# One transposing DMA for each quantized weight, and a new order of loads and of VectorE's work ahead of the first chunk

**Trace summary.** The page is one execution under the profiler, slowest core; times in us unless marked ns, Lnnn a source line. Parts: engine busy times, 40 slices in busy tenths (PEclk is TensorE's granted clock), DMA queues, the critical chain, the costliest instruction groups (busy, mean ns, idle before and its releaser), DMA issues.

```text
span 447.4 us, 7776 instructions
## 1 busy us (share of the span) xinstructions
PE 399.5 (89%) x3016; PEld 210.2 (47%) x3016; DVE 339.4 (76%) x760; ACT 182.1 (41%) x289; POOL 85.3 (19%) x92
## 2 busy tenths in 40 slices
PE   0479577499979999999999999999999999999995
PEld 0346233255544554546455454645554555344441
DVE  7879996587999959598866959896778843556564
ACT  3765457464427544023762302467322153221211
POOL 0002266001120400021220002026720000033433
PEclk9999899599999999999999999999999999999999
DMA  7969526892011133301214230111330000098662
GB/s 230 423 197 342 126 71 168 195 371 95 1 25 14 23 70 131 112 9 26 25 24 118 95 94 0 23 23 30 84 123 0 1 1 1 0 180 173 150 157 94
DMA packets 57517, 45.04 MB, mean 101 GB/s; under 512 B 41456, under 2 KB 43536, under 8 KB 56848
## 3 DMA queue, kind: packets, MB, share of 16 engines
q1 hardware_dynamic: 56336, 42.28, 34.2%
q0 software_dynamic: 1152, 2.36, 2.2%
HBM read 30.92 MB, written 4.28 MB: 79 GB/s over the span
## 4 chain that ended last, share of the span: by engine, by line
PE 53%; DVE 26%; ACT 7%; DMA 5%; issue 4%; SPq 3%; POOL 1%; POOLq 0%; DVEq 0%; ACTq 0%
PE out L1186 29%; PE row L1186 8%; PE misc L1186 5%; PE row L1277 5%; DMA X<-w 4%; PE row L1179 3%; DVE mid L881 2%; DVE mid L880 2%; DVE small L832 2%; DVE row_tiles L840 2%; DVE row_tiles L839 1%; ACT mid L528 1%; PE turned L1186 1%; DVE small L827 1%; DVE mid L991 1%
## 5 line engine op out<-in xcount | busy, mean ns | idle before, releaser
L1186 PE MATMUL row<-row_tiles,X 128*128 128x512 f16 x192 | 44.4, 380 | 1.1 <-DVE X L996 1.1
L1186 PE MATMUL out<-mid,M 128*128 128x512 f16 x192 | 44.3, 380 | 0.2
L1186 PE MATMUL out<-Wqk,mid 128*128 128x512 f16 x192 | 43.1, 379 | 0.6 <-DVE mid L964 0.2
L1186 PE MATMUL out<-mid,Wc 128*128 128x512 f16 x192 | 42.8, 380 | 0.0
L1186 PE MATMUL out<-mid,Wf 128*128 128x512 f16 x192 | 42.7, 379 | 0.0
L509 ACT ACTIVATE row_tiles<-row_tiles,cst,small 128x512 f32<-128x512 f32 x32 | 25.9, 808 | 40.7 <-DVE small L834 40.3
L378 POOL TENSOR_TENSOR small<-small,cst 128x1 f32<-128x1 f32 x16 | 6.9, 434 | 179.2 <-DVE small L829 141.3
L415 POOL TENSOR_TENSOR mid<-mid,gamma_row 128x512 f32<-128x512 f32 x16 | 20.3, 1268 | 95.7 <-DVE mid L1165 95.7
L1277 PE MATMUL row<-toeplitz,x_in_chunk 128*64 128x512 f32 (+3 forms) x224 | 33.4, 454 | 3.1 <-issue 3.1
L386 POOL TENSOR_TENSOR row_tiles<-row_tiles,b_row 128x512 f32<-128x512 f32 x16 | 20.6, 1297 | 75.4 <-DVE row_tiles L870 75.3
L1186 PEld LDWEIGHTS row<-row_tiles,X 128*128 128x128 f16 x192 | 18.5, 98 | 24.7 <-DVE X L996 2.1
(11 more groups left out here) (246 smaller groups left out, 759.2 us busy)
## 6 DMA issues: line engine op xcount, KB each, us to landing
toeplitz<-s_kernels SPq DMA_DIRECT2D x14, 512.0 KB, 4.3
x_in_chunk<-xT SPq DMA_DIRECT2D x16, 256.0 KB, 4.6
out<-mid SPq DMA_DIRECT2D x16, 256.0 KB, 2.6
mid<-masks_p SPq DMA_DIRECT2D x2, 1024.0 KB, 11.0
mid<-masks_n SPq DMA_DIRECT2D x2, 1024.0 KB, 13.0
X<-w SPq DMA_DIRECT2D x2, 1024.0 KB, 15.6
Wf<-AsN SPq DMA_DIRECT2D x1, 1024.0 KB, 7.8
X<-Wc SPq DMA_DIRECT2D x1, 1024.0 KB, 11.0
```

What stands on the lines that cost most here:

```text
L1186: last = P.matmul(o, lhsT(a), rhs(b), start=start and n == 0, stop=stop and n == NP)
```

**Old kernel.**

| what | value |
|---|---|
| time, median of 3 | 448.23 us (448.21 to 448.28) |
| the profiled execution's own time | 449.24 us |
| its span | 447.4 us |
| PE busy | 399.5 us (89%) |
| DVE busy | 339.4 us (76%) |
| ACT busy | 182.1 us (41%) |

**Reference program.**

```python
def _fake_quant_lastdim(x):
    s = jnp.max(jnp.abs(x), axis=-1, keepdims=True) / QMAX
    s = jnp.maximum(s, 1e-08)
    return jnp.clip(jnp.round(x / s), -QMAX, QMAX) * s
...
h = _layernorm(vit_embeds, gamma, beta)      # vit_embeds: the masked convolution
h = _dyn_quant_linear(h, w1, b1)             # einsum('bti,oi->bto', quant(x), quant(w)) + b
h = jax.nn.gelu(h, approximate=False)
h = _dyn_quant_linear(h, w3, b3)
...
x = x + _L0_ffn_ref(_L0_cond_ref(x, ...), ...)
x = x + _L1_ffn_ref(_L1_cond_ref(x, ...), pos_masks, neg_masks, ...)
```

**Modification.**

- w1's load is issued ahead of the four mask loads instead of behind them.
- Each weight is transposed by one DMA of 128 x 2048 instead of four of 128 x 512, into a tile laid out as (output block, input block, 128); the products read the new layout.
- w3's transpose is issued ahead of the second layer's four row tiles instead of between the second and third. ScalarE makes w3's integers in one go, behind the first gelu.
- The row of w1's scales is made on TensorE from the scales and an identity, without the four scaled identities on VectorE.
- On VectorE, the second factors come behind the fourth scaled row tile, and the low part of M1's first block behind w3's clipping.

```diff
@@ sync engine
+            sp.dma_start(w1n, w1.rearrange(kp, p=128)).then_inc(ld["w1"], 16)
             for i in range(2):
                 half = slice(16 * i, 16 * i + 16)
                 sp.dma_start(planes[:, 0, half], masks_p[:, half]).then_inc(sem["masks"][i], 16)
                 sp.dma_start(planes[:, 1, half], masks_n[:, half]).then_inc(sem["masks"][i], 16)
-            sp.dma_start(w1n, w1.rearrange(kp, p=128)).then_inc(ld["w1"], 16)
...
             def turn_weight(i):
-                for o in range(KD):
-                    sp.wait_ge(sem["wq_int"], 4 * i + o + 1)
-                    sp.dma_start_transpose((w1q, w3q)[i][:, :, 128 * o:128 * o + 128], wint[i][:, o, :]
-                                           ).then_inc(sem["wq_turned"][i], 16)
+                sp.wait_ge(sem["wq_int"], 4 * i + KD)
+                sp.dma_start_transpose((w1q, w3q)[i][:, :, :, :].rearrange("p o k m -> p (o k) m"),
+                                       wint[i][:, :, :].rearrange("p o n -> p (o n)")).then_inc(sem["wq_turned"][i], 16)
...
             turn_rows(0, sem["clip1"])
-            turn_rows(0, sem["clip2"], (0, 1))
             turn_weight(1)
-            turn_rows(0, sem["clip2"], (2, 3))
+            turn_rows(0, sem["clip2"])
@@ scalar engine
-            gelu(0, 0), t2(0, 0), gelu(0, 1), i2(0), t2(0, 1)
-            integer_weight(1, (0, 1))
+            gelu(0, 0)
+            integer_weight(1)
+            t2(0, 0), gelu(0, 1), i2(0), t2(0, 1)
             gelu(0, 2)
             m1_hi(2)
             i2(1)
-            integer_weight(1, (2, 3))
             gelu(0, 3), t2(0, 2), i2(2)
@@ vector engine
             norm(0, 0)
-            for i in range(KD):
-                step(TS(gx[:, i, :], ident, wsc[:, i:i + 1], None, Mu))
-            own()
-            V.memset(nothing, 0.0).then_inc(sem["sw_diag"], 1)
             masked(0, 2), first_clip1(0), norm(0, 1), masked(0, 3), first_clip1(1), norm(0, 2)
             weight_scale(1)
             first_clip1(2), norm(0, 3)
-            m1_low(0)
             scaled(0, 0), first_clip1(3), scaled(0, 1)
             clipped_weight(1)
+            m1_low(0)
+            gelu_max(0, 0), scaled(0, 2), gelu_max(0, 1), first_clip2(0), scaled(0, 3)
             factors(1, rest, T - HC)
-            gelu_max(0, 0), scaled(0, 2), gelu_max(0, 1), first_clip2(0), scaled(0, 3)
             m1_low(1)
@@ tensor engine
-                pe.wait_ge(sem["sw_diag"], 1)
+                pe.wait_ge(sem["wq_scale"], 1)
                 for o in range(KD):
-                    last = mm(U[:, 128 * o:128 * o + 128], one, gx[:, o, :], True, True)
+                    last = mm(U[:, 128 * o:128 * o + 128], wsc[:, o:o + 1].to_broadcast([128, 128]), ident, True, True)
...
-                    last = mm(YB[j % 2][:, :], qT[:, k, 128 * j:128 * j + 128], w1q[:, k, :], k == 0, k == KD - 1)
+                    last = mm(YB[j % 2][:, :], qT[:, k, 128 * j:128 * j + 128], w1q[:, :, k, :], k == 0, k == KD - 1)
...
-                    last = mm((YB[0], YB[1], U, TB)[o][:, :], w3q[:, k, 128 * o:128 * o + 128], qT[:, k, :],
+                    last = mm((YB[0], YB[1], U, TB)[o][:, :], w3q[:, o, k, :], qT[:, k, :],
                               k == 0, k == KD - 1)
```

More of the change, by code:

```diff
@@ L81, in build @@
         Wrf = sb("Wrf", [128, KD, E])
-        w1q = sb("w1q", [128, KD, D], bf16)
-        w3q = sb("w3q", [128, KD, D], bf16)
+        w1q = sb("w1q", [128, KD, KD, 128], bf16)
+        w3q = sb("w3q", [128, KD, KD, 128], bf16)
         Wc = sb("Wc", [128, NP, KD, D], fp16)
@@ L141, in build @@
         planes = mid(0, 32, u8).rearrange("p (s g n) -> p s g n", s=2, g=32)
-        first_toep = [toep[:, 0], toep[:, 1]] + [w[:, :, :].rearrange("p k n -> p (k n)").bitcast(fp32).rearrange(
-            "p (s n) -> p s n", s=2) for w in (qT, w3q)]
+        first_toep = [toep[:, 0], toep[:, 1]] + [w.bitcast(fp32).rearrange("p (s n) -> p s n", s=2) for w in (
+            qT[:, :, :].rearrange("p k n -> p (k n)"), w3q[:, :, :, :].rearrange("p o k m -> p (o k m)"))]
         wint = [mid(4 * i, 4, bf16).rearrange("p (o n) -> p o n", o=KD) for i in range(2)]
@@ L152, in build @@
         la3, lb3 = bet, bb1
-        w3s = [w[:, :, :].rearrange("p k n -> p (k n)").bitcast(fp32).rearrange("p (k n) -> p k n", k=2)
+        w3s = [w[:, :, :, :].rearrange("p o k m -> p (o k m)").bitcast(fp32).rearrange("p (k n) -> p k n", k=2)
                for w in (w1q, w3q)]
@@ L213, in build @@
             "zeros kargs expm1 mag_ready mag_exp sin_args sines big_args big_sine s4_factors "
-            "k_ready k_copied k_final kd_written k_rest_written wq_scale wq_rounded wq_clipped wq_int sw_diag sw_ps "
+            "k_ready k_copied k_final kd_written k_rest_written wq_scale wq_rounded wq_clipped wq_int sw_ps "
             "sw_row onehot as_hi as_lo ag_ps ag_drained w2_bits w2_ps w2_ready "
@@ L1282, in g1 @@
                 if first and j == 0:
-                    pe.wait_ge(sem["wq_turned"][0], 64)
+                    pe.wait_ge(sem["wq_turned"][0], 16)
                 pe.wait_ge(sem["turned"][j % 2], turned_rows(c, 0, j))
@@ L1302, in g2 @@
                 if first:
-                    pe.wait_ge(sem["wq_turned"][1], 64)
+                    pe.wait_ge(sem["wq_turned"][1], 16)
                 if o == 0:
```

**Predicted.** It took VectorE's row work, then the transposing-DMA queue, to bound the opening, and TensorE the unchanged loop. Gains less costs landed the last transpose at 83.7 us, products 1.3 us earlier: 448.2 - 1.3 = 446.9 us, range 444.9 to 448.3.

**After the run.** The kernel now needs 0.74% less time.

| what | before | after |
|---|---|---|
| time, median | 448.22 us (447.95 to 448.28) | 445.26 us (444.80 to 446.01) |
| ratio to before, 95% interval | | 0.9926 [0.9908, 0.9944] |
| the profiled execution's own time | 449.24 us | 444.80 us |
| its span | 447.4 us | 443.0 us |
| PE, DVE, ACT busy | 399.5, 339.4, 182.1 us | 399.2, 337.4, 181.9 us |

The kernel became 2.96 us faster (0.7%), more than the forecast 1.3 us and inside its range.

What follows compares the result with a forecast made beforehand.

Steps and rivals of the forecast that it cites:

- The queue gives 1.65 us: Opening's transpose queue: with one w3 transpose issued some 10 us earlier, the last row tile goes out when ready, gaining 1.65 us.
- w3's integers, 2.8 us, now stand ahead of the first rounding, the factors stand between row tiles, and the last integers come at 81.2 us: Second layer's opening: four w3 roundings (about 0.7 us each, ScalarE) and moved factors bring last integers at 81.2, not 80.82 us.
- the 1 us that it had gained by then: Opening, before the row tiles: gain from w1's earlier load (0.2 us) and the dropped scaled identities (0.77 us).
- The factors between the row tiles cost: VectorE, opening: 4.9 us of second factors, no longer filling the first gelu wait, stand between second and third row tile.
- w1's early load gives 0.2 us: Opening: w1 lands before VectorE wants it, but masking the second row tile waits for the first convolutions; 0.2 us gained.
- The identities give 0.77 us: VectorE, opening: the four scaled identities disappear, gaining 0.77 us.
- All later work shifts with the start of the products: Everything behind the second layer's first products: shifts with their start, 1.3 us earlier, giving 446.9 us.

**Why the time fell, and by more than was forecast.**

**The main cause is the place of w3's preparation.** Its transpose now goes out ahead of the second layer's row tiles, and its integers are made in one go behind the first gelu. With this alone the kernel before went from 448.68 to 445.63 us (ratio 0.9924), as much as the full change (0.9926). With w3's four transposes put back behind the second row tile in the changed kernel, the gain was gone (449.38 us, ratio 1.0012). How many DMAs turn a weight makes no measurable difference (0.9937 with four).

It works in two ways. Before, the last row tile's integers ended at 80.82 us, but its transpose stood behind w3's 5.2 us of issues and went out at 82.47: 1.65 us. And w3's two groups of integers, 1.32 us each, stood in ScalarE's list between the row tiles, while ScalarE had waited 3.36 us for VectorE just ahead of them. In the run with this part alone they were done in that wait, the first rounding wasn't held back, and the last tile's integers ended at 78.77 us. That run reached its first gelu 0.57 us earlier for reasons outside the edit. So 80.82 - 78.77 - 0.57 = 1.5 us came from ScalarE and 1.65 from the queue, 3.1 us together. Of the 2.6 us of integers only 1.5 reached the last tile, as other waits came in: 0.74 us for the clip of the second tile, and 1.15 for the slot of the third (the row tiles take turns in two slots, and one comes free when the transpose out of it has landed).

The two parts don't simply add. No run moved the integers alone in the kernel before. In the changed kernel with only w3's transpose put back, the integers stayed early, and the last tile then waited 3.17 us for the queue. By that run, ScalarE's part is worth something only where the queue is clear.

**"The queue gives 1.65 us": right, but only half of what the move brings.** After, the last tile's transpose goes out 0.01 us behind its integers. When a transfer is taken out of a queue, the preparation that moves with it counts too.

**"w3's integers, 2.8 us, now stand ahead of the first rounding, the factors stand between row tiles, and the last integers come at 81.2 us": this is the step that failed.** They came at 78.57. The forecast allowed 18.7 us from the first gelu (63.5 less the 1 us that it had gained by then) to the end of the last integers. It took 78.57 - 61.37 = 17.20 us, against 80.82 - 63.51 = 17.31 before: the row work did not get longer. These 1.5 us are the size of the error in the time. The prediction counted w3's integers only as a cost in their new place, and not that they left the path between the row tiles. In the part-alone run the new place cost nothing: the first rounding stood 4.00 us behind the first gelu, exactly as before (67.51 - 63.51 and 66.94 - 62.94). In the full change, where VectorE's factors no longer lengthen that wait, the scale was ready at 63.10 us and the integers held the first rounding to 64.36, a cost of 1.3 us; still it came 2.99 us behind the gelu instead of 4.00. The rest of the difference to 81.2 is an earlier first gelu (61.37 instead of 62.5), and as much was no effect of the change: the convolutions started 1.1 us earlier in the profiled execution of after, and with w1's load put back they started just as early.

**"The factors between the row tiles cost": the wait is there, its price isn't shown.** VectorE's 4.35 us of factors (67.68 to 72.03) stand between the first and the second clip, and ScalarE waits 3.43 us there. From the first gelu to the last transpose's issue the kernel before took 18.96 us, with w3's place alone 15.85, and the full change 17.22. So 1.4 us of the part's gain is lost there, and what the other parts give ahead of the gelu makes up for it, as the whole times are the same. But putting the factors back in the full change didn't recover it (446.99 us, 17.35 us): the first rounding came 1.4 us later, and the third tile then waited 2.27 us for its slot, behind a transpose that took 6.60 us to land. With w3's place alone that transpose took 5.50 us. The two kernels differ, among other things, in that w3 is turned by one DMA in the first and by four in the second, and no run with early factors varies this. Why the transpose was slow isn't settled. w3's transpose and gathers of other weights were under way at the time.

**"w1's early load gives 0.2 us": nothing contradicts it.** With the load put back the kernel took 446.0 us (ratio 0.9929 against 0.9926), but each ratio is known to about 0.002 either way, or 1 us.

**"The identities give 0.77 us": fits, not proven.** With them put back it took 446.59 us, 0.8 us more by the ratios, within overlapping intervals.

**"All later work shifts with the start of the products".** It did up to the clock. The products started 3.96 us earlier in the trace, but the first product of the second weight behind them (L1180, L1186 before) 5.08 us earlier (91.10 to 86.02), because before the first of them ran at half clock. 0.6 us of that lead was lost at 128 us, where the changed kernel in turn ran at a lower clock (24 products took 1.48 us instead of 0.89), so that the spans differ by 4.4 us. The medians differ by 2.96, and how much of that is clock isn't known. The sum of 446.9 us was 1.6 us too high, about what the failed step was off.

**What to carry to other kernels.**

A transfer's place in a queue and the work that prepares it are one thing. Price both, and look for the idle time of the preparing engine before you count its work as a cost. Where several small moves come in one change, run the one that unblocks the queue alone: here it gave as much as the full change, and the rest came to nothing measurable. To compare edits to a stretch in the middle, measure between two events inside it. The full change and the three variants whose edits lie outside it or don't bind in it (four DMAs, w1's load, identities) gave 17.22 to 17.23 us, while whole times of the same kernel spread by 1 to 2 us (447.49 to 449.71 in 20 executions of the kernel before).

**What the runs showed of the hardware.**

**TensorE's clock behind a wait.** The second layer's first products, before and after (timeline):

```profile
85.10 3.57 PE L1179 MATMUL row<-qT,w3q 128*128 128x512 bf16 x8 [5.37 <-DMA qT<-row_integers]
...
81.14 1.89 PE L1173 MATMUL row<-qT,w3q 128*128 128x512 bf16 x8 [2.78 <-DMA qT<-row_integers]
```

Windows in the trace before (PEclk 0.50 is 1.2 GHz, 1.00 is 2.4 GHz; columns: window, length, PE, PEld, DVE, ACT, POOL busy, PEclk, DMA share, GB/s):

```profile
80.00:85.00 5.00, 0.00 (x0) 0.00 (x0) 2.89 (x8) 3.05 (x7) 0.00 (x0) 0.51 0.61 121
85.00:86.50 1.50, 1.40 (x4) 0.58 (x5) 0.00 (x0) 0.00 (x0) 0.00 (x0) 0.50 0.73 205
...
91.10:93.00 1.90, 1.90 (x10) 0.88 (x10) 1.86 (x4) 0.59 (x1) 0.00 (x0) 1.00 1.08 389
```

and after:

```profile
81.10:82.70 1.60, 1.56 (x8) 0.76 (x9) 1.06 (x5) 0.00 (x0) 0.00 (x0) 1.00 0.84 264
```

Before, TensorE stood idle for 5.37 us ahead of the products and ran the first of them at 1.2 GHz. The Trainium skill, "TensorE: Matmul & The Clock Gate", in the section on the HAM clock gate, says that the throttled state is the default and that activity releases it; the rows before agree (0.51 in the idle stretch, 1.00 from 91.10 us on). After, it stood idle for 2.78 us and ran them at 2.4 GHz. From the first product to the start of the next stage took 91.10 - 85.10 = 6.00 us before and 86.02 - 81.14 = 4.88 after: 1.1 us of the two traces' difference. The run with w3's place alone idled 3.45 us and had 0.65 of full speed between 82.0 and 86.5 us.

The idle time alone doesn't decide it. With w1's load put back the products came behind 3.85 us of idle time, and the same stretch took 87.92 - 81.94 = 5.98 us; with the factors put back it was 4.09 us and 88.60 - 83.39 = 5.21. And the same 96 products behind nearly the same wait ran fast before (first row) and at first at half clock after (second row):

```profile
132.78 2.97 PE L1186 MATMUL out<-mid,BG 128*128 128x64 f16 x96 [2.95 <-DVE mid L959]
...
127.69 4.24 PE L1180 MATMUL out<-mid,BG 128*128 128x64 f16 x96 [2.96 <-DVE mid L957]
```

So what the clock gives or takes in one trace isn't a property of the edit alone.

**A transposing DMA is slow to land.** DMA issues of after, 60 to 84 us (out<-in, KB each, median us from issue to landing):

```profile
X<-WcT SPq DMA_DIRECT2D x1, 1024.0 KB, 5.7
...
qT<-row_integers SPq DMA_TRANSPOSE x5, 3.3
...
w3q<-mid SPq DMA_TRANSPOSE x1, 7.4
```

w3's 128 x 2048 bf16 elements (512 KB) took 7.4 us, while a plain load of twice the size landed in 5.7 us some 15 us later. Gathers and a row tile's transpose ran beside it, so that its time alone isn't known; it took 6.0 to 9.6 us in the other runs with a single DMA. w1's, without gathers, took 4.4 us here and 5.4 to 5.6 in the other runs. The Trainium skill, "Advanced Engine Details and Errata", in the section on the X-Bar transpose, says that transposing DMAs are as fast as regular ones on this chip; these rows don't bear that out at this size. Its issue holds the queue, too: 3.32 us for the single w3 DMA (2.27 for w1's; 2.28 to 3.66 for either in the other runs), 5.20 for four of a quarter of the size.
